# Softmax sums and head scaling of a per-token attention moved from VectorE to GpSimd, with a new static order of the stages

### Which function is being tuned?

```python
q, k, v = ...                                  # (b, t, 16 heads, 8)
att = einsum('bthd,btgd->bthg', q, k) / sqrt(8)
att = softmax(att, axis=-1)                    # over the 16 heads g
out = einsum('bthg,btgd->bthd', att, v)
x = x + out @ Wout + bout + moe0(xn)           # 8 experts, top 2, and a shared expert
# layer 1: convolution, pooled linear attention, MLP ("chain"), and 14 experts, top 2
x = x + attn1(xn) + moe1(xn)
```

### Which lines change?

POOL gets two new stages: "total" sums 16 exponentials by adding halves (8, 4, 2, 1), "scale" multiplies the heads by the reciprocals. DVE drops its sum of exponentials and the scaling multiply and instead waits for `att_totaled` and signals `att_summed`. `head_sum` and `head_rec` get two buffers. In the plan the two stages are added, several assumed costs change, and all places and shakes of the order are new (34 shakes before, 60 after).

```diff
+        halved = sb("halved", [P, 2, H, 8])
-        head_sum = piece(att_work, 10784, [2, H])
-        head_rec = piece(att_work, 10816, [2, H])
+        head_sum = [piece(att_work, 10784 + 32 * i, [2, H]) for i in range(2)]
+        head_rec = [piece(att_work, 10848 + 32 * i, [2, H]) for i in range(2)]
...
+            def total(c, h):
+                pool.wait_ge(prob_ready, c * 2 + h + 1)
+                if c or h:
+                    pool.wait_ge(att_totaled, c * 2 + h)
+                part, g = score[:, 2 * h:2 * h + 2, :, :], nc.gpsimd
+                L.link(g.tensor_tensor(halved[:, :, :, :], part[:, :, :, 0:8], part[:, :, :, 8:16], ALU.add))
+                for n in (4, 2):
+                    L.link(g.tensor_tensor(halved[:, :, :, 0:n], halved[:, :, :, 0:n], halved[:, :, :, n:2 * n], ALU.add))
+                g.tensor_tensor(head_sum[h], halved[:, :, :, 0], halved[:, :, :, 1], ALU.add).then_inc(att_totaled, 1)
+
+            def scale(c, h):
+                pool.wait_ge(att_summed, c * 2 + h + 1)
+                out_t = att[:, 2 * h:2 * h + 2, :].rearrange("p t (h d) -> p t h d", d=DH)
+                nc.gpsimd.tensor_tensor(out_t, out_t, head_rec[h].unsqueeze(3).to_broadcast([P, 2, H, DH]),
+                                        ALU.mult).then_inc(att_done, 1)
...
             def att_feature(c):                      # PE
-                pe.wait_ge(att_done, c + 1)
+                pe.wait_ge(att_done, 2 * (c + 1))
             def att_qkv(c, t):                       # ACT
-                    act.wait_ge(att_done, c - 1)
+                    act.wait_ge(att_summed, 2 * (c - 1))
             def att_sum(c, t):                       # DVE
+                if c:
+                    dve.wait_ge(att_totaled, (c - 1) * 2 + t // 2 + 1)
             def att_weight(c, t):                    # DVE
+                wait_read(t)
                 if t % 2 == 0:
                     dve.wait_ge(prob_ready, c * 2 + h + 1)
-                    v.reduce_sum(head_sum, score[:, 2 * h:2 * h + 2, :, :], axis=AX.X)
             def att_result(c, t):                    # DVE
                 if t % 2 == 0:
-                    v.reciprocal(head_rec, head_sum)
-                summed[t % 2] = L.mark(v.reduce_sum(att[:, t, :]..., prod_v[t % 2], axis=AX.X))
-                if t % 2 == 1:
-                    dve.wait_ge(dve_step, max(summed))
-                    out_t = att[:, 2 * h:2 * h + 2, :].rearrange("p t (h d) -> p t h d", d=DH)
-                    last = v.tensor_tensor(out_t, out_t, head_rec.unsqueeze(3).to_broadcast([P, 2, H, DH]), ALU.mult)
-                    if t == TILES - 1:
-                        last.then_inc(att_done, 1)
+                    dve.wait_ge(att_totaled, c * 2 + h + 1)
+                    if c:
+                        dve.wait_ge(att_done, c * 2 + h - 1)
+                    v.reciprocal(head_rec[h], head_sum[h])
+                last = v.reduce_sum(att[:, t, :]..., prod_v[t % 2], axis=AX.X)
+                if t % 2 == 0:
+                    summed[0] = L.mark(last)
+                else:
+                    last.then_inc(att_summed, 1)
+                    halves[0] += 1
```

In the plan (costs in us; the places of all stages change besides):

```diff
-                p.stage("POOL", "roots", ("again", layer, batch), 8.0, -98, rooted)
+                p.stage("POOL", "roots", ("again", layer, batch), 6.0, -98, rooted)
-            p.stage("PE", "prep", ("shape",), 4.8, ...)
+            p.stage("PE", "prep", ("shape",), 8.0, ...)
-                p.stage("PE", "att", ("qkv", ahead, t), 0.5, ...)
+                p.stage("PE", "att", ("qkv", ahead, t), 0.65, ...)
+            p.stage("POOL", "scale", ("total", c, h), 2.0, -97, ("ACT", ("exp", c, h)))
-                p.stage("DVE", "att", ("weight", c, t), 2.8 if t % 2 == 0 else 2.2, ...)
+                p.stage("DVE", "att", ("weight", c, t), 2.2, ...)
-                p.stage("DVE", "att", ("out", c, t), 2.4 + 0.25 * (t % 2), ..., ("PE", ("attT", c - 1)))
+                p.stage("DVE", "att", ("out", c, t), 2.4 - 0.16 * (t % 2), ..., ("PE", ("attT", c - 1)), ("POOL", ("total", c, h)))
+            p.stage("POOL", "scale", ("scale", c, h), 1.0, -97, ("DVE", ("out", c, 2 * h + 1)))
-            p.stage("POOL", "gather", ("gather", layer, c, t), 2.9, ...)
+            p.stage("POOL", "gather", ("gather", layer, c, t), 2.6, ...)
```

More of the change, by code:

```diff
@@ L171, in route_of @@
     return next(r for r, route in enumerate(ROUTES) if route[0] == layer and c in route[1])
[L175 to L188, removed]
+NORM_AT = dict(zip(NORMS, (-1314, -494, -1285, -1572, 610, 69, 140, 279, 1384)))
+ROUTE_AT = (-2387, -2007, 152, -528, -269)
+BLOCKS_AT = ((-550, -212, 788, 1003), (535, 94, 88, -401), (335, 883, 1053, 529), (-143, -65, 137, 2125), (-986, -246, -4, -214))
+CHAIN_AT = {0: (-159, -693, 160, -269), 1: (-625, -31, 41, 522), 2: (-77, 336, -1079, -1592),
+            3: (1483, 714, 704, 1486), 4: (-376, -1004, 609, 100), 5: (-2319, -1040, -2287, -2990),
+            6: (1759, 2087, 1768, 780), 7: (591, 196, -92, -187)}
+ATT_AT = (-259, 601, 81, 193, 841, 130, 812, 1265, 564, 874, 2065, 1203, 1411, -662, 1353, 1898)
+OUT_AT = (462, 181, 536, 766, 717, -54, 847, 1340, 1072, 1733, 807, 1134, 120, -999, 1027, 1725)
+MIX_AT = {0: (-758, -508, -479, -725), 1: (-1268, 1525, 311, 2465)}
+POOL_AT = ((1416, 223, -743, -1253, -846), (384, 1361, 176, -20), (-588, -229, 11, 259))
+SHAKES = (1038497, 3818066, 7611267, 8656575, 15815351, 16599332, 18293998, 23639323, 28509508, 28533265, 34535867,
[6 rows of a table added]
 class Plan:
@@ L394, in plan @@
             p.stage("ACT", "prep", ("prep",), 1.5, at, ("PE", ("prep",)))
-            p.stage("PE", "prep", ("shape",), 4.8, at, (("ACT", ("prep",)), 5.0), ("DVE", ("means",)))
+            p.stage("PE", "prep", ("shape",), 8.0, at, (("ACT", ("prep",)), 5.0), ("DVE", ("means",)))
         p.stage("PE", "logits", ("ranks", r), 0.42, at + 1, ("DVE", ("route", r)))
@@ L405, in plan @@
         if behind >= 0:
-            p.stage("PE", "att", ("attT", behind), 0.5, at + 0.5, ("DVE", ("out", behind, 3)), ("DVE", ("hid", c, 1)))
+            p.stage("PE", "att", ("attT", behind), 0.5, at + 0.5, ("POOL", ("scale", behind, 1)), ("DVE", ("hid", c, 1)))
             p.stage("ACT", "att", ("attT", behind), 0.65, at + 0.5, ("PE", ("attT", behind)))
@@ L411, in plan @@
                         ("ACT", ("qkv", ahead, 1)))[t]
-                p.stage("PE", "att", ("qkv", ahead, t), 0.5, at + 2 + t, need, ("DVE", ("shape",)), ("ACT", ("xT", ahead)),
+                p.stage("PE", "att", ("qkv", ahead, t), 0.65, at + 2 + t, need, ("DVE", ("shape",)), ("ACT", ("xT", ahead)),
                         ("DVE", ("hid", c, 1)))
@@ L437, in plan @@
             for t in (2 * h, 2 * h + 1):
-                p.stage("DVE", "att", ("sum", c, t), 2.24, at + 1 + t % 2 * 0.5)
+                p.stage("DVE", "att", ("sum", c, t), 2.24, at + 1 + t % 2 * 0.5, ("POOL", ("total", c - 1, t // 2)))
             p.stage("DVE", "att", ("shift", c, h), 1.34, at + 2)
@@ L441, in plan @@
         for h in range(2):
+            p.stage("POOL", "scale", ("total", c, h), 2.0, -97, ("ACT", ("exp", c, h)))
+        for h in range(2):
             at = OUT_AT[c] + 2 * h
             for t in (2 * h, 2 * h + 1):
-                p.stage("DVE", "att", ("weight", c, t), 2.8 if t % 2 == 0 else 2.2, at + t % 2 * 0.5,
+                p.stage("DVE", "att", ("weight", c, t), 2.2, at + t % 2 * 0.5,
                         ("ACT", ("exp", c, h)))
             for t in (2 * h, 2 * h + 1):
-                p.stage("DVE", "att", ("out", c, t), 2.4 + 0.25 * (t % 2), at + 1 + t % 2 * 0.5, ("PE", ("attT", c - 1)))
+                p.stage("DVE", "att", ("out", c, t), 2.4 - 0.16 * (t % 2), at + 1 + t % 2 * 0.5,
+                        ("PE", ("attT", c - 1)), ("POOL", ("total", c, h)))
+            p.stage("POOL", "scale", ("scale", c, h), 1.0, -97, ("DVE", ("out", c, 2 * h + 1)))
     for r, (layer, chunks, _) in enumerate(ROUTES):
@@ L487, in plan @@
         for t in range(TILES):
-            p.stage("POOL", "gather", ("gather", layer, c, t), 2.9, at,
+            p.stage("POOL", "gather", ("gather", layer, c, t), 2.6, at,
                     (("ACT", ("bs", SEG_BASE[r] + SEG_BLOCKS[r] - 1)), 2.5),
@@ L522, in plan @@
                   normed(1, c))
-            chain("PE", 1, u, 0.75, one("ACT", 0, u), ("DVE", ("chain", past, 22, u)))
-            chain("ACT", 1, u, 0.85, one("PE", 1, u))
-            chain("PE", 2, u, 3.4, one("ACT", 1, u))
+            chain("PE", 1, u, 0.6, one("ACT", 0, u), ("DVE", ("chain", past, 22, u)))
+            chain("ACT", 1, u, 0.65, one("PE", 1, u))
+            chain("PE", 2, u, 3.57, one("ACT", 1, u))
         own = pair in DVE_CHAINS
@@ L531, in plan @@
             chain("ACT", 4, u, 1.6, ("DVE" if own else "POOL", ("chain", pair, 3)))
-            chain("PE", 5, u, 0.85, one("ACT", 4, u))
+            chain("PE", 5, u, 0.6, one("ACT", 4, u))
             chain("ACT", 5, u, 0.65, one("PE", 5, u))
```

(39 more changed lines are left out.)

### What does the profiler show before the change?

The page is one execution under the profiler, slowest core; times in us unless marked ns, Lnnn a source line. Parts: engine busy times, 40 slices in busy tenths (PEclk is TensorE's granted clock), DMA queues, the critical chain, the costliest instruction groups (busy, mean ns, idle before and its releaser), DMA issues.

```text
span 1203.5 us, 18537 instructions
## 1 busy us (share of the span) xinstructions
PE 1011.1 (84%) x5571; PEld 771.9 (64%) x5571; DVE 1064.8 (88%) x1959; ACT 651.2 (54%) x1518; POOL 666.4 (55%) x706
## 2 busy tenths in 40 slices
PE   4956449999988989898926697898799899999996
PEld 3544237877766867676615465767687678877863
DVE  5599999999998999999999999999999999654725
ACT  3252215445453655576513565776567777766663
POOL 2088888872087871042878887200286366777425
PEclk9656669999999999899957798999799999999999
DMA  9961116776657553132112113857285678766872
GB/s 330 314 178 42 37 60 199 233 205 178 196 155 212 139 141 88 45 89 64 44 46 83 41 44 103 238 147 225 70 272 151 178 233 257 225 193 194 251 200 75
DMA packets 179778, 185.77 MB, mean 154 GB/s; under 512 B 23231, under 2 KB 136895, under 8 KB 179551
## 3 DMA queue, kind: packets, MB, share of 16 engines
q1 hardware_dynamic: 118191, 127.62, 35.7%
q0 software_dynamic: 16384, 33.59, 9.5%
q10 hardware_dynamic: 45104, 23.37, 6.7%
HBM read 128.98 MB, written 59.19 MB: 156 GB/s over the span
## 4 chain that ended last, share of the span: by engine, by line
DVE 41%; PE 19%; issue 6%; ACT 2%; ACTq 0%; DVEq 0%
DVE att_work L1746 6%; DVE att_work L1720 5%; DVE att_work L1716 5%; DVE att_work L1737 5%; PE M L1195 3%; PE M L1163 3%; DVE x_all L1763 2%; DVE ch_stats L1802 1%; PE A L1314 1%; PE A L1289 1%; PE A L1319 1%; DVE stats L1568 1%; DVE act_b L1691 1%; DVE att_work L1725 1%; DVE xn_all L1763 1%
## 5 line engine op out<-in xcount | busy, mean ns | idle before, releaser
L1050 POOL DMA_INDIRECT rows<-ys,pos_u x256 | 282.2, 1102 | 200.8 <-issue 125.7
L1037 POOL DMA_INDIRECT xs<-xn_all,pos_u x256 | 328.3, 1283 | 111.0 <-issue 76.7
L1195 PE MATMUL M<-w_ring,act_b 128*128 128x128 f32 x1304 | 185.2, 286 | 5.2 <-ACT xbT L1378 3.8
L1163 PE MATMUL M<-xbT,w_ring 128*128 128x128 f32 (+1 forms) x992 | 174.4, 313 | 13.7 <-ACT xbT L1378 8.3
L1195 PEld LDWEIGHTS M<-w_ring,act_b 128*128 128x128 f32 x1304 | 163.9, 194 | 32.8 <-issue 16.8
L1163 PEld LDWEIGHTS M<-xbT,w_ring 128*128 128x128 f32 x992 | 141.2, 194 | 35.1 <-ACT xbT L1378 16.4
L1737 DVE TENSOR_TENSOR att_work<-att_work 128x2048 f32<-128x2048 f32 x64 | 144.9, 2284 | 0.0
L1716 DVE TENSOR_TENSOR att_work<-att_work 128x2048 f32<-128x2048 f32 x64 | 144.8, 2285 | 0.0
L1720 DVE TENSOR_REDUCE att_work<-att_work 128x256 f32<-128x2048 f32 x64 | 144.5, 2276 | 0.0
L1746 DVE TENSOR_REDUCE att_work<-att_work 128x128 f32<-128x2048 f32 x64 | 142.5, 2249 | 0.0
L1398 ACT COPY yb<-M 128x256 f32<-128x256 f32 x163 | 60.9, 373 | 119.0 <-PE M L1195 112.7
(11 more groups left out here) (307 smaller groups left out, 1953.7 us busy)
## 6 DMA issues: line engine op xcount, KB each, us to landing
w_ring<-packed SPq DMA_DIRECT2D x170, 289.0 KB
xb<-xs SPq DMA_DIRECT2D x163, 128.0 KB
ys<-yb ACTq DMA_DIRECT2D x163, 128.0 KB
w_ring<-wgu SPq DMA_DIRECT2D x78, 256.0 KB
xs<-rows SPq DMA_DIRECT2D x17, 640.0 KB, 9.0
w_ring<-wd SPq DMA_DIRECT2D x78, 128.0 KB
x_all<-x SPq DMA_DIRECT2D x8, 512.0 KB, 11.5
xs<-xn_all,pos_u POOLq DMA_INDIRECT x256, 2.2
```

The source lines that it names most:

```text
L1037: pool.indirect_dma_start(xs[ROUTES[r][2]], bass.IndirectOffsetOnAxis(ap=pos_u[:, s, t:t + 1], axis=0), xn_all[:, t, :], None).then_inc(sc ...
L1050: pool.indirect_dma_start(rows[:, n % ROWS_RING, t, s, :], None, ys[r], bass.IndirectOffsetOnAxis(ap=pos_u[:, s, at:at + 1], axis=0))\
L1163: last = nc.tensor.matmul(M1[:, f * BT + s * n:f * BT + (s + 1) * n], weights(slot, layer, s)[:, f * P:(f + 1) * P], xbT[:, b % 2, s * n:( ...
L1195: last = nc.tensor.matmul(bank[:, t * D:(t + 1) * D], act_b[:, b % 2, f, t * P:(t + 1) * P], down[:, f * D:(f + 1) * D], start=(layer == 0 ...
```

### What were the times without the change?

| | |
|---|---|
| Time, median of 3 runs | 1206.47 us (1204.75 to 1214.6) |
| Profiled execution, its own time | 1205.32 us |
| Its span | 1203.5 us |
| DVE busy | 1064.8 us (88%), 1959 instructions |
| PE busy | 1011.1 us (84%), 5571 |
| POOL busy | 666.4 us (55%), 706 |
| ACT busy | 651.2 us (54%), 1518 |
| Mean granted TensorE clock | 0.907 |

### What was predicted before the run?

VectorE was taken to bound about 100 to 1000 us, with TensorE nearly full in places; of 35.4 us taken off VectorE about 20 were expected to come off the end, giving 1186 us, range 1168 to 1208.

### Faster or slower?

Slower: a run takes 2.6% more time than it did.

| | us |
|---|---|
| Time before, median | 1207.03 (1204.75 to 1214.6) |
| Time after, median of 4 runs | 1238.84 (1236.34 to 1244.72) |
| Ratio after / before | 1.0262, 95% interval 1.0235 to 1.0289 |
| Profiled execution after, its own time | 1236.34 |
| Its span | 1234.5 |

A forecast was written before the change was run, and what follows sets the result against it.

The forecast's parts named there:

- VectorE bounds the stretch: Layer 0's attention fills VectorE, 98 to 99% busy from about 100 to 1000 us; as sole bound, 35 us sooner.
- of its 35 us about 20 come off the end: Of 35 us taken off VectorE about 20 shorten the kernel; part only turns into waits for the nearly full TensorE.
- The places: Around 100 to 200 and 600 to 700 us TensorE idles for routing and scatters; VectorE's shorter queue pulls work ahead there.
- GpSimd's 70 us find room on the average: GpSimd, busy 666 of 1204 us, has room on average for the moved work, about 70 us, but not everywhere.
- the counter-case: GpSimd's totals and scales delay both scatter stretches, 10 us lost in each, ending near 1218 us; slower by over 1%: 0.09.
- The size of that work: Five GpSimd operations per half chunk, at most 0.62 us each: at most 3.1 us a half, 99 in all, rather 70.
- The relief itself: VectorE gives up sums over the exponentials, 21.7 us, and scaling of the heads, 13.7 us: together 35.4 us.
- The new order is taken as neutral: The new order of the engines was given no effect, though it could bring or lose some us by itself.

### Why was the prediction wrong?

The prediction was 1186 us (1168 to 1208) and faster by over 1% with a chance of 0.66; the kernel took 1238.8 us against 1207.0, ratio 1.0262 (1.0235 to 1.0289). The main cause is double. The order found anew has expert blocks stand behind attention, and by itself it costs 36.5 us. And GpSimd, which issues the indirect DMAs of scatters and gathers one after the other, delays the blocks by the added arithmetic and makes VectorE's own operations longer, which costs about as much as VectorE's relief brings. In three steps between medians (taken on different chips, where the kernel before took 1205.3 to 1208.0 us):

```
same work as before, only the new order:           1205.3 -> 1241.7   +36.5
VectorE relieved, GpSimd with narrow stand-ins:    1241.7 -> 1212.7   -29.0
GpSimd's full sums and scalings:                   1212.7 -> 1238.8   +26.1
```

The stand-ins, one operation over 32 elements for each sum and each scaling, still took GpSimd 44.2 of 108.3 us, so the second step has some of GpSimd's cost in it, and the third not all.

The terms hang on the order and are not the same elsewhere. In the old order the move alone, with its stages put where their inputs were ready, took 1264.6 us against 1205.3 (+59.3). So the new order is 26 us better for the moved work than the old one was, and 36 us worse for the unmoved work; in neither order does the move bring more than 3 us.

Point by point:

- VectorE bounds the stretch, and of its 35 us about 20 come off the end: the size of this step held. With both groups left out and next to nothing done in their stead, the kernel before took 1187.8 us against 1208.0, 20.2 us less (ratio 0.9826, 0.9778 to 0.9873). The places did not hold: the gain was to come around 100 to 200 and 600 to 700 us, but the first block came out 2 us later, the third scatter began only 6 us sooner, and the rest came behind it. To that extent the 20 were luck. Nor did 98% busy mean that the end follows VectorE alone.
- GpSimd's 70 us find room on the average, since it is busy 666 of 1204 us: this is the step that failed. The prediction saw that GpSimd was 80 and 82% busy in two stretches, but its sum had no term for that; the delay of scatters stood only in the counter-case, with 10 us each. The work was 108.3 us. In the kernel before with the like additions and multiplications put into GpSimd's queue, on a scratch tile that nobody waits for, the two scatters took 133.7 and 115.5 us instead of 117.1 and 105.4, VectorE waited 23.4 us for expert blocks instead of 1.6, and the kernel took 1255.7 us against 1208.1 (+47.5). GpSimd is idle over 40% of the time in the kernel before, and still work added to its queue delayed what stood behind it.
- The size of that work: five operations of at most 0.62 us were assumed, 3.1 us a half at most, and rather 70 us in all. The 0.62 us were those of an addition on one partition; on 128 it took 0.73 us. The medians of the five come to 2.4 us a half and 76 in all, near the 70, but measured were 3.4 us and 108.3. The rest lies in single long operations, nearly all beside a VectorE product of two operands. The scaling took 0.65 us in the median, but 1.85 us at its upper quartile and 2.67 at most. Of 18 GpSimd sums and scalings over 1.1 us, 16 began while one of VectorE's 128x2048 products ran; of the 142 shorter ones one did. With the scaling cut to 32 elements it still took 927 ns on average.
- The relief itself was 16.1 us of VectorE's busy time and not 35.4, since VectorE's own operations got longer beside GpSimd's: adding gathered rows into x took 393 ns in the mean instead of 346 (the 15 of 128 that took over 450 ns each met a GpSimd addition or multiplication; before, none took so long), the product with v 2320 instead of 2284. With all sums and scalings back on VectorE in the new order its busy time was 1065.6 us, as before.
- "The new order is taken as neutral": this failed too. With all of the work on VectorE it alone took 1241.7 us against 1205.3 (ratio 1.0292, 1.0251 to 1.0333). TensorE's queue has the first expert block behind the shared expert's product, which waited 10.7 us for an addition that VectorE did 12 us later than in the kernel before (186 and 174 us). With the old order up to the end of the first group of blocks and the new one behind it, the time was still 1239.5 us: two waits of 11.1 and 11.8 us for attention then held up the second group.
- The counter-case (1218 us, GpSimd's queue delays two scatters by 10 us each) named a right mechanism and was too small, and it had the order's part not at all. Its sum does not come out either: 20 us lost on 1206 are 1226, and it does not say what takes 8 off. In the changed kernel the two scatters took 13.4 and 17.3 us longer (130.5 and 122.7 us), the first group of blocks is done 31 us late (357 instead of 326 us), and the end is 31 us late.

The changed kernel's own timeline shows how the two engines meet (start, us, engine, line; L1071, L1073 and L1074 are GpSimd's sum, L1779 is VectorE's product with v):

```profile
238.42 0.73 POOL L1071 TENSOR_TENSOR halved<-att_work 128x256 f32<-128x256 f32 x1
238.72 0.98 DVE L1768 TENSOR_TENSOR att_work<-att_work 128x512 f32<-128x512 f32 x1
...
239.22 3.10 POOL L1073 TENSOR_TENSOR halved<-halved 128x128 f32<-128x128 f32 x2
...
239.63 2.54 DVE L1779 TENSOR_TENSOR att_work<-att_work 128x2048 f32<-128x2048 f32 x1
...
242.40 0.24 POOL L1074 TENSOR_TENSOR att_work<-halved 128x32 f32<-128x32 f32 x1
```

The two small additions of L1073 take 3.10 us together, and are over about when VectorE's product of L1779 is (242.17); their medians are 0.46 and 0.29. The Trainium skill says in "SBUF — State Buffer", section Who interferes with whom, that a VectorE instruction with two inputs in SBUF contends with a GpSimd instruction that reads SBUF. The same page of the Trainium skill says, in the section Summary: rules for kernel authors, that the second of the two to issue fully blocks until the first finishes. The 16 of 18 above agree, and VectorE's sums over one input, beside which 49 of the short GpSimd operations began, agree with its sentence that one input does not contend. The Trainium skill says in "GPSIMD Engine Reference", section Engine selection, that a two-input operation is about twice as slow on GpSimd as on VectorE; here the undisturbed scaling took 0.65 us against 0.43 on VectorE, 1.5 times as long, and for this size what was measured holds. The total took 1.7 us in four undisturbed steps against 0.68 us of one VectorE sum.

What stays open: whether a search over the old order with GpSimd's stages in it would find a kernel below 1205 us; how the order's 36 us split over its places, of which two were seen; and what of GpSimd's cost comes through its queue and what through VectorE's longer operations (14.2 us of VectorE's busy time in the last of the three steps, 13.0 in the kernel with work on a scratch tile). TensorE's granted clock does not explain the changed kernel (0.918 in the profiled run, 0.907 before); in the kernel with the scratch work it was somewhat lower (0.887 to 0.905, beside 0.902 to 0.918), and its share of the 47.5 us was not taken apart. A kernel with the old order and sums on GpSimd only outside scatters and gathers was not tried.

### What carries over to other kernels?

An engine that issues indirect DMAs from its own queue is a serial resource with a path of its own: before arithmetic is moved onto it, look at what waits for its last DMA, not at its busy share, and price the work by what it delays. Here taking 64 of 108 us of arithmetic off GpSimd gave back 26 us, and putting 113 us on it cost 47, while VectorE's relief was worth 20 to 29. And a static order found for one distribution of work is part of that distribution: run the old work in the new order and the new work in the old order before either is credited or blamed.

### What did the runs show of the hardware?

- GpSimd's additions of the total on 128 partitions, undisturbed: 0.73 us for 256 elements, 0.46 for 128, 0.29 for 64 and 0.24 for 32, beside 0.96 us and 0.30 us of idle time for most of the indirect DMAs of 128 rows; some took 2 us and more, and the mean of those that scatter was 1.23.
- While VectorE runs a product of two operands in SBUF, a GpSimd operation as small as 32 elements takes up to 2.28 us. Of the 50 GpSimd sums and scalings in the changed kernel that began beside one of VectorE's one-input sums, one took over 1.1 us, and beside that one a product had begun as well.
- GpSimd's arithmetic costs VectorE too: its busy time was 1077.8 us instead of 1064.8 when GpSimd worked on a scratch tile only.
